# One set of moment operations and one pow for the two layer norms of a step

## What was changed

The statistics, moments and reciprocal roots of both norms lie in one tile each, with an axis of length two for the norm. VectorE now takes the statistics of norm 1 (quad k+2) first, then adds the attention, takes the statistics of norm 2 (quad k-1), and does the six moment operations once, on both norms' columns. GpSimd does one pow on both. A step with only one norm, or with norms of different numbers of tiles, does what each needs on its own; all signals are one per step.

```diff
+    def norms_at(k):
+        return [(norm, j) for norm, j in ((0, k + 2), (1, k - 1)) if 0 <= j < QUADS]
+    def norms_in_one(k):
+        norms = norms_at(k)
+        if len(norms) == 2 and shape.tiles(k + 2) == shape.tiles(k - 1):
+            return [(slice(0, 2), shape.tiles(k - 1))]
+        return [(slice(norm, norm + 1), shape.tiles(j)) for norm, j in norms]
...
-        def inverse_root(rstd, moments, var_done, rstd_done, j):
-            n = shape.tiles(j)
-            pool.wait_ge(var_done, j + 1)
-            pool.tensor_tensor(rstd[:, 0:n], moments[:, 5, 0:n], minus_half[0:TOKENS, 0:n], ALU.pow
-                               ).then_inc(rstd_done, 1)
+        def inverse_roots(k):
+            pool.wait_ge(var_done, k + 3)
+            for norms, n in norms_in_one(k):
+                last = pool.tensor_tensor(rstd[:, norms, 0:n], moments[:, 5, norms, 0:n],
+                                          minus_half[0:TOKENS, norms, 0:n], ALU.pow)
+            last.then_inc(rstd_done, 1)
...
-        def layer_norm_stats(j, stats, moments, sign, stats_done, sums_done, mean_done, var_done):
...
+        def norm_stats(k):
+            for norm, j in norms_at(k):
+                if norm == 1:
+                    add_attention(j)
+                    dve.wait_ge(x1_done, j + 1)
+                else:
+                    wait_for_x(j)
+                for t in range(shape.tiles(j)):
+                    last = dve.bn_stats(stats[:, norm, t, :], tokens_of(j)[:, t, :])
             last.then_inc(stats_done, 1)
+            dve.wait_ge(stats_done, k + 3)
+            for norms, n in norms_in_one(k):
+                even, odd = stats[:, norms, 0:n, 1], stats[:, norms, 0:n, 4]
+                dve.tensor_tensor(moments[:, 0, norms, 0:n], even, odd, ALU.subtract)
+                dve.tensor_tensor(moments[:, 2, norms, 0:n], even, odd, ALU.add)
+                last = dve.scalar_tensor_tensor(moments[:, 1, norms, 0:n], stats[:, norms, 0:n, 2], C * LN_EPS,
+                                                stats[:, norms, 0:n, 5], ALU.add, ALU.add)
+            last.then_inc(sums_done, 1)
...
         def normalise2(j):
-            dve.wait_ge(rstd2_done, j + 1)
+            dve.wait_ge(rstd_done, j + 4)
...
-            if prev:
-                ln2_stats(k - 1)
-            if further and (k + 2 > 0 or from_image):
-                ln1_stats(k + 2)
+            if norms_at(k) and (k > -2 or from_image):
+                norm_stats(k)
```

More of the change, by code:

```diff
@@ L84, in __init__ @@
         self.ones = ctx.enter_context(nc.sbuf_tensor("ones", [P, 512], F32))
-        self.minus_half = ctx.enter_context(nc.sbuf_tensor("minus_half", [P, TILES], F32))
+        self.minus_half = ctx.enter_context(nc.sbuf_tensor("minus_half", [P, 2, TILES], F32))
         self.cleared = nc.alloc_semaphore("ident_cleared")
@@ L92, in make @@
                            pattern=[[-1, P]], channel_multiplier=1)
-        pool.memset(self.minus_half[:, :], -0.5)
+        pool.memset(self.minus_half[:, :, :], -0.5)
         pool.memset(self.ones[:, :], 1.0).then_inc(self.cleared, 1)
@@ L257, in __init__ @@
         self.y = [sb(f"y{i}", [TOKENS, TILES, C]) for i in range(2)]
-        self.stats1, self.stats2 = (sb(f"stats{i}", [TOKENS, TILES, 6]) for i in (1, 2))
-        self.moments1, self.moments2 = (sb(f"moments{i}", [TOKENS, 6, TILES]) for i in (1, 2))
-        self.rstd1, self.rstd2 = (sb(f"rstd{i}", [TOKENS, TILES]) for i in (1, 2))
+        self.stats = sb("stats", [TOKENS, 2, TILES, 6])
+        self.moments = sb("moments", [TOKENS, 6, 2, TILES])
+        self.rstd = sb("rstd", [TOKENS, 2, TILES])
         self.xn1, self.xn2 = (sb(f"xn{i}", [TOKENS, TILES, C]) for i in (1, 2))
@@ L315, in sem @@
         return nc.alloc_semaphore(f"{name}_{label}")
-    x_all, x_t, y, stats1, stats2 = buffers.x_all, buffers.x_t, buffers.y, buffers.stats1, buffers.stats2
-    moments1, moments2, rstd1, rstd2, xn1 = buffers.moments1, buffers.moments2, buffers.rstd1, buffers.rstd2, buffers.xn1
+    x_all, x_t, y, xn1 = buffers.x_all, buffers.x_t, buffers.y, buffers.xn1
+    stats, moments, rstd = buffers.stats, buffers.moments, buffers.rstd
     xn2, xn1_t, xn2_t, att_t, q_t = buffers.xn2, buffers.xn1_t, buffers.xn2_t, buffers.att_t, buffers.q_t
@@ L359, in swin_block @@
         x_cut, x_taken, x_copied = sem("x_cut"), sem("x_taken"), sem("x_copied")
[L360 to L364, removed]
+    stats_done, sums_done, mean_done, var_done, rstd_done = (
+        sem(s) for s in ("stats_done", "sums_done", "mean_done", "var_done", "rstd_done"))
     xn1_done = sem("xn1_done")
@@ L750, in normalise1 @@
             n = shape.tiles(j)
-            inverse_root(rstd1, moments1, var1_done, rstd1_done, j)
             if from_image and j < EARLY:
                 return
-            pool.wait_ge(rstd1_done, j + 1)
+            pool.wait_ge(rstd_done, j + 1)
             if j > 0:
@@ L757, in normalise1 @@
             for t in range(n):
-                last = pool.tensor_scalar(xn1[:, t, :], tokens_of(j)[:, t, :], moments1[:, 3, t:t + 1],
-                                          rstd1[:, t:t + 1], ALU.subtract, ALU.mult)
+                last = pool.tensor_scalar(xn1[:, t, :], tokens_of(j)[:, t, :], moments[:, 3, 0, t:t + 1],
+                                          rstd[:, 0, t:t + 1], ALU.subtract, ALU.mult)
             last.then_inc(xn1_done, 1)
@@ L783, in step @@
                     subtract_max(k, s)
-            if prev:
-                inverse_root(rstd2, moments2, var2_done, rstd2_done, k - 1)
+            if norms_at(k):
+                inverse_roots(k)
             if further:
@@ L805, in _ @@
     def _(dve):
-        def layer_norm_stats(j, stats, moments, sign, stats_done, sums_done, mean_done, var_done):
[L808 to L814, removed]
-            last.then_inc(stats_done, 1)
[L816 to L826, removed]
@@ new lines, in norm_stats @@
+        def norm_stats(k):
[7 more added lines that the diff above has]
+                    last = dve.bn_stats(stats[:, norm, t, :], tokens_of(j)[:, t, :])
+            last.then_inc(stats_done, 1)
+            dve.wait_ge(stats_done, k + 3)
[6 more added lines that the diff above has]
+            last.then_inc(sums_done, 1)
+            dve.wait_ge(sums_done, k + 3)
+            for norms, n in norms_in_one(k):
+                dve.scalar_tensor_tensor(moments[:, 4, norms, 0:n], moments[:, 0, norms, 0:n], 0.25,
+                                         moments[:, 0, norms, 0:n], ALU.mult, ALU.mult)
+                last = dve.tensor_scalar(moments[:, 3, norms, 0:n], moments[:, 2, norms, 0:n], 0.5, None, ALU.mult)
+            last.then_inc(mean_done, 1)
+            dve.wait_ge(mean_done, k + 3)
+            for norms, n in norms_in_one(k):
+                last = dve.scalar_tensor_tensor(moments[:, 5, norms, 0:n], moments[:, 1, norms, 0:n], 1.0 / C,
+                                                moments[:, 4, norms, 0:n], ALU.mult, ALU.add)
+            last.then_inc(var_done, 1)
@@ L828, in normalise2 @@
         def normalise2(j):
-            dve.wait_ge(rstd2_done, j + 1)
+            dve.wait_ge(rstd_done, j + 4)
             for t in range(shape.tiles(j)):
-                last = dve.tensor_scalar(xn2[:, t, :], tokens_of(j)[:, t, :], moments2[:, 3, t:t + 1],
-                                         rstd2[:, t:t + 1], ALU.subtract, ALU.mult)
+                last = dve.tensor_scalar(xn2[:, t, :], tokens_of(j)[:, t, :], moments[:, 3, 1, t:t + 1],
+                                         rstd[:, 1, t:t + 1], ALU.subtract, ALU.mult)
@@ L833, in normalise2 @@
             last.then_inc(xn2_done, 1)
         def normalise1(j):
-            dve.wait_ge(rstd1_done, j + 1)
+            dve.wait_ge(rstd_done, j + 1)
             if j > 0:
@@ L839, in normalise1 @@
             for t in range(shape.tiles(j)):
-                last = dve.tensor_scalar(xn1[:, t, :], tokens_of(j)[:, t, :], moments1[:, 3, t:t + 1],
-                                         rstd1[:, t:t + 1], ALU.subtract, ALU.mult)
+                last = dve.tensor_scalar(xn1[:, t, :], tokens_of(j)[:, t, :], moments[:, 3, 0, t:t + 1],
+                                         rstd[:, 0, t:t + 1], ALU.subtract, ALU.mult)
             last.then_inc(xn1_done, 1)
@@ L846, in copy_x, with wait_for_x @@
             dve.tensor_copy(tokens_of(j), x_ps[0:TOKENS, 0:shape.tiles(j), :]).then_inc(x_copied, 1)
-        def ln1_stats(j):
+        def wait_for_x(j):
             if from_image:
@@ L855, in ln1_stats @@
                 dve.wait_ge(xn1_done, j)
-            layer_norm_stats(j, stats1, moments1, 1, stats1_done, sums1_done, mean1_done, var1_done)
         def v_copy(j):
@@ L919, in place_y @@
             last.then_inc(y_placed, 1)
[L921 to L924, removed]
         def step(k):
@@ L970, in _ @@
             buffers.pad_ones(dve)
-            ln1_stats(0)
+            norm_stats(-2)
             buffers.pad_zeros(dve)
```

## What the kernel has to compute

```python
def _ln(x, g, b):
    m = x.mean(-1, keepdims=True)
    v = ((x - m) ** 2).mean(-1, keepdims=True)
    return (x - m) * jax.lax.rsqrt(v + 1e-05) * g + b

xn = _ln(x, norm1_gamma, norm1_beta)          # norm 1
...
attn = softmax(q @ k.T * scale + bias + mask)  # 6 heads, per window
x = shortcut + (attn @ v) @ proj_w + proj_b
xn2 = _ln(x, norm2_gamma, norm2_beta)         # norm 2
x = x + gelu(xn2 @ mlp_w1 + mlp_b1) @ mlp_w2 + mlp_b2
```

## Where the time went without the edit

| | |
|---|---|
| time, median of 3 runs | 504.52 us (504.3 to 505.04) |
| profiled execution | 502.71 us, span of its slowest core 500.6 us |
| spans of the cores | 494.4 to 500.6 us, granted clock 0.965 to 0.983 of full speed |
| busy | TensorE 92%, VectorE 74%, ScalarE 62%, GpSimd 59% |
| chain that ended last | TensorE 80%, VectorE 13%, ScalarE 2% |
| TensorE's waits for norm 2's tile (L412 on L831), 290 to 485 us | 1.9 us, once |

### Its profile

The page is one execution under the profiler, slowest core; times in us unless marked ns, Lnnn a source line. Parts: engine busy times, 40 slices in busy tenths (PEclk is TensorE's granted clock), DMA queues, the critical chain, the costliest instruction groups (busy, mean ns, idle before and its releaser), DMA issues.

```text
span 500.6 us, 15834 instructions; the slowest of 8 cores (494.4 to 500.6 us)
## 1 busy us (share of the span) xinstructions
PE 459.3 (92%) x6459; PEld 322.1 (64%) x6459; DVE 372.9 (74%) x1385; ACT 311.8 (62%) x534; POOL 294.2 (59%) x435
## 2 busy tenths in 40 slices
PE   6698999999978998888988787999999999999986
PEld 4366677777646775543343455777777777777774
DVE  7878788888858884512643889788888888898751
ACT  1367777777756786162352055677777777778751
POOL 5568698666526442072093358677777777766430
PEclk9899999999999999997999899999999999999996
DMA  5416500000000000043061000000000000000000
GB/s 131 129 14 148 107 5 1 3 1 3 1 2 2 3 3 0 1 123 82 4 174 27 0 3 2 13 15 14 15 13 15 14 15 14 15 14 15 13 13 24
DMA packets 15323, 14.94 MB, mean 30 GB/s; under 512 B 10160, under 2 KB 14036, under 8 KB 14932
## 3 DMA queue, kind: packets, MB, share of 16 engines
q1 hardware_dynamic: 11884, 11.08, 8.7%
q0 software_dynamic: 1536, 2.50, 2.0%
q10 hardware_dynamic: 1832, 0.37, 0.4%
HBM read 6.38 MB, written 2.41 MB: 18 GB/s over the span
## 4 chain that ended last, share of the span: by engine, by line
PE 80%; DVE 13%; ACT 2%; issue 1%; DMA 1%; SPq 1%; POOL 0%; ACTq 0%; DVEq 0%; POOLq 0%
PE bank L550 15%; PE bank L560 11%; PE bank L412 9%; PE bank L497 7%; PE bank L507 7%; PE bank L484 5%; PE bank L472 4%; PE bank L526 4%; PE bank L455 4%; PE bank L1424 4%; PE bank L462 4%; PE bank L1329 1%; PE bank L1289 1%; DVE image L1298 1%; SPq L166 1%
## 5 line engine op out<-in xcount | busy, mean ns | idle before, releaser
L734 POOL TENSOR_TENSOR first_prob<-first_prob,first_row_max 128x512 f32<-128x512 f32 (+1 forms) x39 | 38.5, 991 | 38.4 <-DVE first_row_max L879 38.2
L727 POOL TENSOR_TENSOR last_rstd<-last_moments,minus_half 98x4 f32<-98x4 f32 x32 | 32.6, 1018 | 44.0 <-DVE last_moments L825 44.0
L734 POOL TENSOR_TENSOR last_prob<-last_prob,last_row_max 128x392 f32<-128x392 f32 x48 | 40.6, 849 | 20.7 <-DVE last_row_max L879 20.7
L727 POOL TENSOR_TENSOR first_rstd<-first_moments,minus_half 128x4 f32<-128x4 f32 (+1 forms) x26 | 25.6, 986 | 33.7 <-DVE first_moments L825 33.7
L550 PE MATMUL bank<-last_xn_t,last_w 128*128 128x392 f32 x96 | 44.2, 552 | 1.2 <-ACT last_xn_t L638 1.2
L1527 POOL DMA_DIRECT2D conv_down<-conv_front x48 | 23.7, 502 | 33.7 <-ACT conv_front L1479 33.7
L758 POOL TENSOR_SCALAR last_xn<-last_x_all,last_moments,last_rstd 98x96 f32<-98x96 f32 x56 | 39.3, 712 | 1.5
L550 PE MATMUL bank<-first_xn_t,first_w 128*128 128x512 f32 (+1 forms) x78 | 38.6, 586 | 1.3 <-ACT first_xn_t L638 1.3
L560 PE MATMUL bank<-last_w,last_hid_t 128*98 128x96 f32 x384 | 37.7, 256 | 0.0
L560 PEld LDWEIGHTS bank<-last_w,last_hid_t 128*98 128x98 f32 x384 | 35.5, 170 | 2.2 <-issue 0.7
L638 ACT ACTIVATE last_prob_t<-bank 128x392 f32<-128x392 f32 x48 | 23.1, 505 | 20.9 <-PE bank L497 20.9
(11 more groups left out here) (219 smaller groups left out, 1216.2 us busy)
## 6 DMA issues: line engine op xcount, KB each, us to landing
conv_down<-conv_front SPq DMA_DIRECT2D x48, 50.8 KB, 2.3
conv_down<-conv_front POOLq DMA_DIRECT2D x48, 50.8 KB, 2.1
conv_w_hyper<-L_Wh SPq DMA_DIRECT2D x2, 1188.0 KB, 11.3
y<-last_y SPq DMA_DIRECT2D x16, 147.0 KB
first_x_all<-x SPq DMA_DIRECT2D x1, 1392.0 KB, 7.6
first_x_all<-x SPq DMA_DIRECT2D x1, 768.0 KB, 6.3
first_w<-L_w ACTq DMA_DIRECT2D x2, 144.0 KB
last_w<-L_w SPq DMA_DIRECT2D x2, 144.0 KB
```

What stands on the lines that cost most here:

```text
L727: pool.tensor_tensor(rstd[:, 0:n], moments[:, 5, 0:n], minus_half[0:TOKENS, 0:n], ALU.pow).then_inc(rstd_done, 1)
L734: pool.tensor_tensor(logits, logits, row_max[:, s, 0:2 * n].unsqueeze(2).to_broadcast([P, 2 * n, N]), ALU.subtract).then_inc(sub_done, 1)
```

## On the chip

The kernel now needs 1.0% less time.

The changed kernel takes 499.05 us, median of 4 runs (497.92 to 501.41). The ratio to the kernel before is 0.9896 with a 95% interval of 0.9849 to 0.9943, about 1% faster than the 504.5 us of before. The 503.6 us forecast and its range, 502.4 to 505.0 us, lie above it. Medians and ratios, here and in the experiments, leave out executions in which the cores of one die were held at a lower clock and took longer.

What follows compares the result with a forecast made beforehand. The prediction took TensorE to bound both attention blocks, except in step 1 of each, where VectorE sets the pace. Steady steps give nothing and twice 0.5 us comes off 504.5 us: 503.6 us forecast, range 502.4 to 505.0 us.

Steps and rivals of the forecast that it cites:

- Steady steps give nothing: In the 22 or so steady steps of both attention blocks, norm 2's tile has 0.56 us of slack, so no gain.
- Step 1 of the first block, 0.5 us: VectorE sets the pace there; shared moments save 0.7 us, but normalisation awaits the shared pow, so 0.5 us gained.
- The shared pow on eight columns: GpSimd's pow for both norms in step 1: estimated 1.65 us, ending near 38.45, when the normalisation starts.
- The later attention add: In step 1, norm 1's statistics (0.73 us) precede the add; the delay fits under the later 1.55 us wait.
- Step 1 of the last block, 0.5 us: TensorE idles 1.9 us there; same order as in the first block, so the same gain of 0.5 us.
- 1.0 us in all, comes off 504.5 us: Step 1 of both attention blocks: twice 0.5 us, subtracted from the time of the kernel before.

## Review

### Why the prediction was wrong in size and right in place

**The main cause.** The gain comes from step 1 of each attention block, where TensorE waits for VectorE: with the sharing in that step alone the kernel took 499.97 us, and with it in every step but that one 503.6 us, where the kernel before took 503.5 us beside both. There it has two parts. The step itself, timed from one quad's reciprocal of the softmax sums to the next quad's, is shorter: 11.15 to 10.75 us in the first block and 11.45 to 10.40 us in the last, 1.45 us in all. The rest, some 3 us of the 4.6 us by which the mean of the cores' spans fell (498.7 to 494.1 us), goes with TensorE's clock, granted at 2.4 GHz for more of the time. Among cores with the same mean granted clock of 0.983 the spans are 494.8 us before (15 cores) and 493.4 us after (14 cores), 1.5 us apart, which is the shorter steps alone. Of those 3 us, 1.6 us is shown to follow the wait in step 1; of the other part the profiled executions show 1.2 us at the end of the kernel, and its cause stays open.

**Steady steps give nothing: right.** The prediction found 0.56 us of slack there; sharing in all steps but step 1 left the mean of the cores' spans at 498.3 us (498.7 before).

**Step 1 of the first block, 0.5 us: right.** It gained 0.40 us. The shared pow on eight columns, estimated at 1.65 us from the times for one and four, took 1.66 and releases the normalisation, as argued. The later attention add costs TensorE 1.19 us of waiting instead of 0.55, and that is absorbed by the wait that follows.

**Step 1 of the last block, 0.5 us: too small.** It gained 1.05 us. The prediction took the order of the two blocks to be the same and used the first block's durations. In the last block the first moment operation took 0.81 us instead of 0.17: it read its two inputs from SBUF while GpSimd was in its subtractions (303.09 to 305.55 us) and ended with them, at 305.57. In the kernel before with both statistics taken ahead of any moment operation in that step, but nothing shared, it took 0.17 us and the step 10.7 us; sharing gives the last 0.3 us. In the first block that order alone gave 0.1 us and sharing 0.3 us. The Trainium skill, page "SBUF — State Buffer", section "Who interferes with whom", says that a VectorE instruction with two SBUF inputs contends with a GpSimd instruction that reads SBUF; this trace agrees, with 0.81 against 0.17 us.

**"1.0 us in all, comes off 504.5 us": the step that failed.** It subtracted the shorter wait and left TensorE's speed as it was. But what a wait costs is not over with it. Before the change TensorE idled 1.9 us in the last block's step 1, and on four of eight cores it then ran at 1.2 GHz for a time (from 306 to 322 us the granted clock is 0.89 on core 0 and 1.00 on core 1): the next step took 13.6 us instead of 11.94. After the 1.55 us in the first block two cores had 17.0 us instead of 13.9. That is (4 x 1.65 + 2 x 3.15) / 8 = 1.6 us per core; with the change no core had such a stretch there. With TensorE kept busy in that wait by three unused products, and VectorE as slow as before, no core had it either, and the mean of the cores' spans fell by 1.6 us. The slowest core's time, 502.72 us where the kernel before took 503.5, was not clearly lower, so the run shows the mechanism and its price per core, not the whole gain. On how many cores it strikes differs between executions: with the wait as before the change, in the run that shared everywhere but in step 1, it was four cores in the first block and one in the last, 1.4 us per core. The Trainium skill, page "TensorE: Matmul & The Clock Gate", section "What's actually happening", says that the clock goes by how busy TensorE has been recently, with 1.2 GHz when idle and 2.4 GHz when busy, and that the same kernel has more or fewer products at the lower clock from run to run. The traces agree: the same wait cost 1.65 us on four cores and nothing on the other four.

**What was not seen at all: the end.** The steps after the last quad's reciprocal of the softmax sums have one norm or none and do as before, yet that part took 20.2 to 20.4 us on seven of eight cores before (17.4 on the other) and 18.7 us in the mean after (17.4 to 20.3); the mean gained 19.9 - 18.7 = 1.2 us. It goes with the granted clock, as two cores before the change show, with ends of 20.3 and 17.4 us:

```profile
core 0: us, PE busy (x) PEld busy (x) DVE busy (x) ACT busy (x) POOL busy (x), PEclk, DMA share, GB/s
...
470.00:500.00 30.00, 23.87 (x270) 18.71 (x266) 13.10 (x52) 13.77 (x25) 6.84 (x8) 0.89 0.05 16
...
core 1: us, PE busy (x) PEld busy (x) DVE busy (x) ACT busy (x) POOL busy (x), PEclk, DMA share, GB/s
...
470.00:500.00 30.00, 17.75 (x180) 14.44 (x177) 11.18 (x45) 11.48 (x21) 6.57 (x7) 0.98 0.05 16
```

It goes with step 1 too: about 20 us on seven of eight cores before and with sharing everywhere but in step 1, on none or one where step 1 was shared, and on four each where the kernel before was kept busy in the wait, where only its statistics came first, and where the changed kernel was delayed by 1.07 us. So the moment at which the end arrives seems to decide part of it. What in that moment decides was not settled, and a delay did not simply bring the loss back: the mean of the spans rose by 1.1 us, the delay itself.

In the two profiled executions these sum to 1.45 + 1.6 + 1.2 = 4.3 us, less 0.9 us by which the first quad of the one after came later (its reciprocal of the softmax sums started at 29.1 us in the mean of the cores, 28.2 before; why was not settled), 3.4 us where the mean spans differ by 3.6.

### What to carry to other kernels

Look for the few steps in which the limiting engine waits; lightening an engine that has slack in the others gives nothing. Where TensorE's wait of one or two microseconds is shortened, look in the granted clock of each core at what follows the wait: here a wait of 1.9 us was followed by a loss of 1.65 us on some cores, and one of 1.55 us by up to 3.2 us. Before copying a duration from one stage to another, read the row in both: an operation of the same shape can meet another engine in one of them.

### What the runs showed that was not expected

- Step 1 with TensorE's whole wait (1.9 us in the last block, 1.55 us in the first) was followed by a stretch at 1.2 GHz in 11 of 32 cases, a case being one block on one core. In the profiled executions of the six kernels with the wait shortened or filled it was 1 of 96: sharing with norm 2 first, core 5, where the next step took 13.5 us. On that core TensorE had waited 1.3 us for norm 2, and 0.8 us on the other seven. TensorE's timeline and the stretch in which the clock fell, core 5:

```profile
306.72 0.54 PE L435 MATMUL bank<-ident,last_xn 98*96 98x98 f32 x4 [1.31 <-DVE last_xn L868]
...
308.60 1.68 PE L573 MATMUL bank<-last_xn_t,last_w 128*128 128x392 f32 x2
```

```profile
306.00:322.00 16.00, 15.28 (x235) 11.94 (x235) 13.18 (x51) 10.43 (x19) 12.52 (x20) 0.89 0.04 11
```

- The cores of one execution, with the same instructions, spread over 2 to 9 us, mostly with the granted clock (492.0 us at 0.986 and 499.3 at 0.969 after the change), so the slowest core's time moves by more than many changes do.
- GpSimd's pow goes by columns: 0.55 us for one, 1.03 for four, 1.66 for eight in the first block, so that one shared pow takes 1.66 us where two took 2.06.
